# One matmul for both images' weighted sum, a projection in two column groups, and another order of a software-pipelined transformer kernel

## What was changed

`V` is one tile for both images. `attend` multiplies it with both images' exponentials at once, 24 matmuls of 98 columns for 48 of 49; of the result (each image's values with each image's weights) half is of use. It fills two banks. `normal_o` scales all of it into an `oT` of twice the size, and `project` runs one matmul per image, into output rows 0 to 63 and 64 to 111, with the zeros of `wp` dropping the other image's values. `sums` gets a bank pair of its own. All four engines that compute have another order, with other bank pairs and the waits that belong to them.

```diff
-        V = sb("V", [M2, 4, 2, P, HP, VW])
+        V = sb("V", [M2, 4, P, HP, VW])
...
-        oT = sb("oT", [RO, P, N])
+        oT = sb("oT", [RO, P, 2, N])
...
-        HOME = dict(ctr1=3, var1=3, qk=1, value=1, attend=2, project=2, ctr2=2, var2=3, up=0, upc=1, down=0, turn00=0, turn01=3, turn10=2, turn11=3)
+        HOME = dict(ctr1=0, var1=1, qk=1, value=3, attend=0, sums=1, project=2, ctr2=0, var2=2, up=3, upc=2, down=2, turn00=3, turn01=1, turn10=2, turn11=3)
...
             def normal_o(j):
                 dve.wait_ge(rb_done, gv(j, 1, 1))
+                dve.wait_ge(pv_mm, gv(j, 1, 1))
...
-                dve.tensor_tensor(flat(oT), home("attend")[0:RO, 0, 0:TOK], rb[:, :], ALU.mult).then_inc(oT_done, 1)
+                dve.tensor_tensor(oT[:, :, :, :], strided(home("attend")[0:RO, 0, 0:1], [[128, P], [N, 2], [1, N]]),
+                                  strided(rb[:, 0:1], [[N, P], [0, 2], [1, N]]), ALU.mult).then_inc(oT_done, 1)
...
                 for w in range(P):
-                    for i in range(2):
-                        for h in range(HP):
-                            last = mm(to[32 * h:32 * h + VW, 0, N * w:N * (w + 1)], V[:, j.mod(4), i, w, h, :],
-                                      E[:, j.mod(2), w, h, i, :], start=(i == 0), stop=(i == 1))
+                    for h in range(HP):
+                        last = mm(to[32 * h:32 * h + VW, w // 4, 128 * (w % 4):128 * (w % 4) + 2 * N].rearrange("p (i n) -> p i n", i=2),
+                                  V[:, j.mod(4), w, h, :],
+                                  E[:, j.mod(2), w, h, :, :], start=True, stop=True)
...
-                rolled = strided(oT[:, 0, 0:1], [[WIN, WIN], [N, P], [1, WIN]])
-                mm(home("project")[0:R, 0, 0:TOK], wp[:, j.t], rolled, start=True, stop=True).then_inc(proj_mm, 1)
+                for i, rows in ((0, slice(0, HI)), (1, slice(HI, R))):
+                    rolled = strided(oT[:, 0, i, 0:1], [[WIN, WIN], [2 * N, P], [1, WIN]])
+                    last = mm(home("project")[rows, 0, 0:TOK], wp[:, j.t, rows], rolled, start=True, stop=True)
+                last.then_inc(proj_mm, 1)
```

More of the change, by code:

```diff
@@ L465, in iteration @@
             def iteration(s0, s1, s2, s3, s4, s5, s6):
[L466 to L473, removed]
                 if s1:
                     spread_k(s1, 1)
-                if s3:
-                    less_maximum(s3, 0, 0)
+                if s0:
+                    spread_k(s0, 0)
+                if s1:
+                    less_maximum(s1, 0, 1)
+                if s1:
+                    less_maximum(s1, 1, 0)
+                if s1:
+                    less_maximum(s1, 1, 1)
+                if s1:
+                    less_maximum(s1, 0, 0)
             sweep(pool, iteration)
@@ L608, in iteration @@
                 if s5:
-                    hidden_c(s5)
+                    hidden_ab(s5)
                     normal_table()
+                if s3:
+                    exponentials(s3, 1, 1)
                 if s0:
@@ L614, in iteration @@
                     square2(s4)
+                if s0:
+                    inverse_std1(s0)
                 if s3:
                     exponentials(s3, 0, 0)
+                if s4:
+                    log_var2(s4)
+                if s4:
+                    inverse_std2(s4)
+                if s3:
+                    log_sums(s3)
+                if s3:
+                    inverse_sums(s3)
+                if s2:
+                    exponentials(s2, 1, 0)
+                if s2:
+                    exponentials(s2, 0, 1)
             sweep(act, iteration)
@@ L886, in iteration @@
                     evac_q(s1)
-                if s2:
-                    maxima(s2, 0, 0)
                 if s4:
                     residual1(s4)
-                if s3:
-                    maxima(s3, 1, 1)
+                if s2:
+                    add_bias(s2, 1, 1)
+                if s2:
+                    add_bias(s2, 1, 0)
+                if s2:
+                    maxima(s2, 1, 1)
+                if s2:
+                    maxima(s2, 1, 0)
                 if s5:
@@ L895, in iteration @@
                 if s1:
+                    add_bias(s1, 0, 1)
+                if s2:
+                    maxima(s2, 0, 0)
+                if s1:
+                    add_bias(s1, 0, 0)
+                if s4:
+                    normal2(s4)
+                if s1:
                     evac_va(s1)
+                if s0:
+                    normal1(s0)
+                if s1:
+                    maxima(s1, 0, 1)
                 if s1:
                     evac_vb(s1)
[L899 to L910, removed]
             sweep(dve, iteration)
@@ L1183, in iteration @@
                     elif s6:
-                        pe.wait_ge(x2_done, gv(s6, 1, 1))
+                        pe.wait_ge(hAB_done, gv(s6, 1, 1))
+                    up(s5)
+                if s0:
+                    if s4:
+                        pe.wait_ge(oT_done, gv(s4, 1, 1))
+                    elif s2:
+                        pe.wait_ge(bias_done[0][0], gv(s2, 1, 1))
+                    elif s5:
+                        pe.wait_ge(sq2_done, gv(s5, 1, 1))
                     elif s3:
                         pe.wait_ge(bias_done[1][0], gv(s3, 1, 1))
-                    if s2:
+                    elif s1:
+                        pe.wait_ge(sq1_done, gv(s1, 1, 1))
+                    center1(s0)
+                if s4:
+                    if s5:
+                        pe.wait_ge(hC_done, gv(s5, 1, 1))
+                    elif s3:
+                        pe.wait_ge(exp_done[1][0], gv(s3, 1, 1))
+                    elif s6:
+                        pe.wait_ge(x2_done, gv(s6, 1, 1))
+                    project(s4)
+                if s2:
+                    if s0:
+                        pe.wait_ge(sq1_done, gv(s0, 1, 1))
+                    elif s4:
+                        pe.wait_ge(oT_done, gv(s4, 1, 1))
+                    elif s2:
+                        pe.wait_ge(bias_done[0][0], gv(s2, 1, 1))
+                    elif s5:
+                        pe.wait_ge(sq2_done, gv(s5, 1, 1))
+                    elif s3:
+                        pe.wait_ge(bias_done[1][0], gv(s3, 1, 1))
+                    if s1:
+                        pe.wait_ge(q_done, gv(s1, 1, 1))
+                    elif s3:
+                        pe.wait_ge(exp_done[0][1], gv(s3, 1, 1))
+                    elif s4:
+                        pe.wait_ge(lo_done, gv(s4, 1, 1))
+                    elif s2:
                         pe.wait_ge(bias_done[0][1], gv(s2, 1, 1))
[L1189 to L1192, removed]
+                    ready()
                     scores(s2, 1)
@@ L1250, in iteration @@
                 if s0:
-                    if s0:
-                        pe.wait_ge(sq1_done, gv(s0, 1, 1))
+                    if s2:
+                        pe.wait_ge(bias_done[1][1], gv(s2, 1, 1))
+                    elif s1:
+                        pe.wait_ge(q_done, gv(s1, 1, 1))
                     elif s3:
                         pe.wait_ge(exp_done[0][1], gv(s3, 1, 1))
-                    elif s5:
-                        pe.wait_ge(va2_done, gv(s5, 1, 1))
                     elif s4:
-                        pe.wait_ge(exp_done[1][1], gv(s4, 1, 1))
-                    elif s1:
-                        pe.wait_ge(va1_done, gv(s1, 1, 1))
+                        pe.wait_ge(lo_done, gv(s4, 1, 1))
                     var1(s0)
-                if s5:
-                    down_c(s5)
                 if s4:
-                    if s4:
-                        pe.wait_ge(x1_done, gv(s4, 1, 1))
+                    if s2:
+                        pe.wait_ge(bias_done[1][0], gv(s2, 1, 1))
+                    elif s0:
+                        pe.wait_ge(sq1_done, gv(s0, 1, 1))
+                    elif s4:
+                        pe.wait_ge(oT_done, gv(s4, 1, 1))
                     elif s5:
@@ L1285, in iteration @@
                     turn_scores(s3, 0, 0)
-                if s3:
+                if s1:
+                    if s4:
+                        pe.wait_ge(sq2_done, gv(s4, 1, 1))
+                    elif s2:
+                        pe.wait_ge(bias_done[1][0], gv(s2, 1, 1))
+                    elif s0:
+                        pe.wait_ge(sq1_done, gv(s0, 1, 1))
                     if s0:
                         pe.wait_ge(va1_done, gv(s0, 1, 1))
+                    elif s2:
+                        pe.wait_ge(bias_done[1][1], gv(s2, 1, 1))
+                    elif s1:
+                        pe.wait_ge(q_done, gv(s1, 1, 1))
                     elif s3:
                         pe.wait_ge(exp_done[0][1], gv(s3, 1, 1))
-                    elif s5:
-                        pe.wait_ge(va2_done, gv(s5, 1, 1))
                     elif s4:
-                        pe.wait_ge(exp_done[1][1], gv(s4, 1, 1))
-                    turn_scores(s3, 1, 1)
```

(77 more changed lines are left out.)

118 lines of the change are left out of this document (25 added, 93 removed).

## The program it belongs to

```python
xn = layer_norm(x)                          # over 48 channels
q, k, v = windows(roll(xn)) @ qkv_w + qkv_b # 64 windows an image, 6 heads
attn = softmax(q * 8**-0.5 @ k.T + bias + mask)      # 49 x 49 a window and head
out = (attn @ v) @ proj_w + proj_b
x = x + roll_back(out)
x = x + gelu(layer_norm(x) @ w1 + b1) @ w2 + b2      # 48 -> 192 -> 48
```

## Baseline

| | before |
|---|---|
| time, median of 3 | 6106.42 us |
| profiled execution, its time / span | 6115.04 / 6113.2 us |
| TensorE matmul busy | 5627.0 us (92%), 132482 instructions |
| VectorE busy | 4339.7 us (71%) |
| ScalarE busy | 4046.7 us (66%) |
| GpSimd busy | 2757.1 us (45%) |
| mean granted TensorE clock | 0.955 |

### Profiler output for the unedited kernel

One profiled execution on the slowest core, in us unless ns is written; L12 is line 12 of the kernel. 1 busy time (PEld: TensorE's weight loads), 2 busy tenths in 40 slices (PEclk: granted clock), 3 DMA queues, 4 the chain that ended last, 5 costly groups with the idle time before them and its releaser, 6 DMA issues.

```text
span 6113.2 us, 308676 instructions
## 1 busy us (share of the span) xinstructions
PE 5627.0 (92%) x132482; PEld 3835.9 (63%) x132482; DVE 4339.7 (71%) x7753; ACT 4046.7 (66%) x6155; POOL 2757.1 (45%) x2457
## 2 busy tenths in 40 slices
PE   6799999999999999999999999999999999999987
PEld 3566666666666666666666666666666666666655
DVE  6677767777777777677777777767777677777764
ACT  0267766776777777676777677767776676677670
POOL 4344444444444444444444444444444444444430
PEclk7699989999999999999999999999999999999995
DMA  7201100111111111111111111111111111111108
GB/s 233 84 26 27 28 25 25 28 28 26 29 26 27 29 27 28 26 27 28 28 26 29 27 29 27 29 26 27 29 27 27 26 27 26 27 29 27 26 26 271
DMA packets 288668, 242.64 MB, mean 40 GB/s; under 512 B 43577, under 2 KB 282907, under 8 KB 287003
## 3 DMA queue, kind: packets, MB, share of 16 engines
q1 hardware_dynamic: 246802, 179.90, 11.1%
q0 software_dynamic: 8192, 22.49, 1.1%
q10 hardware_dynamic: 32282, 20.03, 1.1%
HBM read 112.93 MB, written 109.36 MB: 36 GB/s over the span
## 4 chain that ended last, share of the span: by engine, by line
PE 85%; issue 6%; DVE 6%; DMA 3%; ACTq 0%; ACT 0%; SPq 0%; DVEq 0%; POOL 0%
PE pA L1087 10%; PE pS L1062 10%; PE pA L1095 9%; PE pB L1012 6%; PE pS L1035 6%; PE pA L1104 6%; PE pS L1145 5%; PE pS L1074 5%; DVE S L762 5%; PE pS L1050 5%; PE pS L1124 4%; PE pB L1074 4%; PE pA L1074 4%; PE pB L1004 3%; PE pS L1155 2%
## 5 line engine op out<-in xcount | busy, mean ns | idle before, releaser
L463 POOL TENSOR_TENSOR S<-S,mx 113x588 f32<-113x588 f32 x1536 | 1805.3, 1186 | 746.8 <-DVE mx L775 734.9
L449 POOL TENSOR_TENSOR Kbd<-KT,headmask 128x588 f32<-128x588 f32 x768 | 896.7, 1168 | 2316.0 <-DVE KT L784 2315.0
L762 DVE TENSOR_TENSOR S<-pS,bias 113x588 f32<-113x588 f32 x1536 | 1112.2, 766 | 928.9 <-PE pS L1062 928.8
L775 DVE TENSOR_REDUCE mx<-S 113x12 f32<-113x588 f32 x1536 | 1167.9, 760 | 25.5
L1087 PE MATMUL pA<-E,V 113*32 113x49 f32 x36864 | 657.0, 209 | 147.8 <-issue 147.2
L1087 PEld LDWEIGHTS pA<-E,V 113*32 113x32 f32 x36864 | 586.7, 111 | 271.0 <-issue 271.0
L562 ACT ACTIVATE lo<-pA 96x392 f32<-96x392 f32 x384 | 189.1, 492 | 752.5 <-PE pA L1095 752.5
L558 ACT ACTIVATE E<-pB 113x588 f32<-113x588 f32 x768 | 507.3, 661 | 234.1 <-PE pB L1074 221.3
L1095 PE MATMUL pA<-E,keyones 113*32 113x392 f32 x4608 | 623.3, 507 | 32.2 <-issue 32.2
L1074 PE MATMUL pB<-ident,S 113*113 113x113 f32 x4608 | 632.0, 274 | 11.2 <-issue 10.8
L1062 PE MATMUL pS<-Kbd,Qt 24*49 24x147 f32 x24576 | 611.4, 297 | 17.1 <-issue 11.3
(11 more groups left out here) (131 smaller groups left out, 8827.8 us busy)
## 6 DMA issues: line engine op xcount, KB each, us to landing
xin<-xT SPq DMA_DIRECT2D x384, 98.0 KB, 2.0
xT<-xout SPq DMA_DIRECT2D x384, 98.0 KB, 1.9
xin<-xT SPq DMA_DIRECT2D x384, 73.5 KB, 1.9
xT<-xout SPq DMA_DIRECT2D x384, 73.5 KB, 2.0
xT<-cm POOLq DMA_DIRECT2D x128, 171.5 KB, 3.8
cm<-xT SPq DMA_DIRECT2D x128, 171.5 KB, 3.4
tm<-in_x SPq DMA_DIRECT2D x128, 147.0 KB
out<-tm ACTq DMA_DIRECT2D x128, 147.0 KB
```

What stands on the lines that cost most here:

```text
L449: return pool.tensor_tensor(y, x, m, ALU.mult)
L463: pool.tensor_tensor(s, s, m, ALU.subtract).then_inc(sub_done[half][wh], 1)
L762: dve.tensor_tensor(strided(S[:, b, w, 0, 0, 0:1], [[KEYS, 2], [2 * KEYS, 2 * HP], [1, N]]), strided(pS[0:M2, 2 * wh, 0:1], [[512, 2], [N, ...
L775: dve.tensor_reduce(m, s, AX.X, ALU.max).then_inc(mx_done[half][wh], 1)
```

## Expected

TensorE was taken to bound the kernel. Per step, 0.15 + 0.2 + 0.6 + 0.25 us came to 1.2 us, over 384 steps 460 us: 6106 - 460 = 5646, forecast 5650 us, 8 times in 10 between 5430 and 5900.

## Timing with the edit

The edit saved 4.3% of the run time.

The changed kernel took 5845.02 us, the median of 4 runs (5835.26 to 5865.72), beside 6116.45 us for the kernel before in the same runs: a ratio of 0.9566, with a 95% interval from 0.9523 to 0.9608. In a second comparison it took 5835.52 us against 6061.48 us, 0.9622 (0.9572 to 0.9672). The profiled execution has a span of 5840.0 us.

A forecast was written before the change was run, and what follows sets the result against it.

The forecast's parts named there:

- Pauses of issue: TensorE pauses on the weighted sum with only issue seen, 0.6 us per step; fewer instructions there take off 0.25 us.
- The wait for the banks: TensorE waits 0.94 us per step for the bias addition freeing the scores' banks; the new order takes off 0.6 us.
- The weighted sum and the projection: On TensorE, halving the weighted sum's matmuls takes off 0.15 us per step, the projection in two groups 0.2 us.
- On the other engines: VectorE, with about 0.4 us more for oT, and ScalarE stay ahead within a step of some 12.6 us.
- The price of the other outcome: Three or four new bank waits late by 0.78 us: step about 0.4 us longer, 6250 us; slower has chance 0.07.

The follow-up runs named there:

- the other kernel: The kernel before, in its old order, with the merged weighted sum and its projection, and 120 iterations in a loop body for 40: 5705.02 us, 0.946.

## Review

### Why the prediction was right in direction and range, and 195 us too low

Forecast was 5650 us (5430 to 5900), faster with a chance of 0.90; measured were 5845.02 us. The main cause of the gain is that the merged weighted sum takes 24 matmuls, which are 48 matmul instructions and 48 weight loads, off a long dense stretch of TensorE's queue, where its instructions had run out: in the loop the pauses at that place fell from 138.8 us to none. Put into the old order alone, with the projection that goes with it, the merge took the kernel to 0.9609 and 0.9517 of its time before, on two chips. The new order alone took it to 0.9903.

That the time fell into the range is in part luck. Of the 1.2 us a step that the forecast took off, 0.95 us were to come from the step in which nothing unusual happens (0.15 for the weighted sum, 0.2 for the projection, 0.6 for a wait), and that step gave 0.12; 0.25 us were to come from the pauses, and the steps over it gave 0.62. The two errors made up for each other in part.

**Pauses of issue: the mechanism was right, and it was sized too small.** The forecast took 0.25 us a step off for fewer instructions where TensorE paused for nothing that the profile shows. Over its undisturbed step (the 10th percentile of all steps) the mean step was longer by 1.16 us before and 0.54 us after: 0.62 us gained, 238 of the 280 us that the loop lost. The listed pauses are 0.66 and 0.28 us of this. The clock is another part: some of the pauses are followed by a stretch at half the clock, 204.8 us in all before and 119.5 us after, so some 42 us of the gain (an estimate, half of the difference). That the pauses are the supply of instructions rests on this. Of the 179 pauses of over 0.5 us in the loop before, 165 ended 1.2 to 1.6 us after the end of a packet of the queue that brings instructions (queue 8), and of the 57 after, 49 did; of moments taken at random 7% would. This queue moved 17.65 MB in 1077 packets before and 15.43 MB in 942 after, a fall by 13% where TensorE's instructions fell from 684 to 592 a step, 13% too. With the sum split again in the new order, the time went back to 0.9973 of before. With almost none of the kernel's own data moved, the pauses stayed (0.43 us a step over the undisturbed one). And six of them, 18.5 to 24 us in all, were the jumps back of the loop: with a loop body three times as long they were gone. The Trainium skill ("Runtime: NRT & Kernel Launch", section "Instruction fetch mechanics") says that instructions come in blocks of 16 KiB, 256 at a time; the 17.65 MB in 1077 packets agree with that size. The same section of the Trainium skill says that fetching is hidden by the pace of issue; here the measurement differs, with 0.28 to 0.66 us of listed pauses a step. The same section of the Trainium skill says that a jump breaks the sequential prefetch; the rows agree, with some 3 to 4 us a jump.

**The wait for the banks was misread; this is the step that failed.** The forecast put TensorE's wait for VectorE's bias addition at 0.94 us a step, the length of the pieces on the chain, and took 0.6 us off. A piece of a chain is as long as the other engine's operation, not as long as the wait. TensorE was at work on a group of transposes (turn01, L1074) for most of it, 3071.71 to 3072.56, where the bias addition ran from 3071.89 to 3072.67. The kernel before, TensorE's instructions in order of time:

```profile
3071.71 0.85 PE L1074 MATMUL pB<-ident,S 113*113 113x113 f32 x6
3072.80 0.56 PE L1035 MATMUL pS<-xn,wk 48*64 48x196 f32 x8 [0.25 <-DVE S L762]
```

So there was only 0.25 us a step to take (83.0 us in 338 waits). The new order did remove it.

**The new order cost about what it saved.** The undisturbed step went from 13.70 to 13.58 us only, though the wait was gone. The chain before has three groups of transposes in a row, of 0.78, 0.59 and 0.59 us; in the changed kernel all four took 0.73 to 0.78. For turn01 it was a wait for ScalarE to read the row sums' bank: with the bank pairs exchanged it took 0.59 us, and the kernel 0.9886 of the changed one's time. For the others the kind of group ahead is what differs: when the weighted sum was moved right behind the row sums, which use the array in the same way, it took 1.35 us for 1.48, and the second of two adjacent groups of transposes 0.61 for 0.78. The Trainium skill ("TensorEngine Tiling (Array Packing)", section "Key Properties") says that a change of the tiling mode drains TensorE; these 0.13 to 0.19 us agree. By the code the old order changes the tiling 11 times a step and the new one 12 times. With the merged sum in both, the old order was faster by 1.1% on one chip (5768.89 us against 5835.52): its mean step was 0.33 us over the undisturbed one, against 0.52, and it had 47.8 us at the lower clock, against 143.3. In the old order the dense stretch of scores, second variance and weighted sum was the one that the merge thinned out; in the new order scores, variance and value projection follow each other, and the merge leaves them as they are. That this is why is argued, not shown: when the value projection was moved away, the difference fell to 0.11 us, but the step was also longer by 0.74 us.

**The weighted sum and the projection gave nearly nothing.** The forecast took 0.15 us and 0.2 us a step. The weighted sum took 1.48 us for 1.53: both forms stream 2,352 columns (24 x 98 and 48 x 49), and half the instructions changed its time by 3% only. The projection took 0.83 for 0.90, and alone, in two groups, it left the kernel at 1.0018 of its time. The price was set by four matmuls of 48 rows side by side in 0.67 us, but these use two row groups as well, and the 96 rows of the projection don't allow that.

**On the other engines** the forecast held for VectorE: its busy time rose by a sixth, and no listed wait of TensorE is for it. For ScalarE it held but for the 0.15 us that turn01 waited for the row sums' bank.

**The price of the other outcome doesn't add up.** The forecast gave 6250 us if three or four new waits came late by 0.78 us each, and put that at 0.4 us a step. Three such waits are 2.3 us, which is 1.1 us more than the 1.2 us that it took off, so by its own numbers it would have been some 6540 us or more. No such wait came: after the change TensorE's listed waits for another engine are 1.0 us in the whole loop.

### What to carry to other kernels

A piece of the chain is an operation, not a wait: take the price of a wait from the list of waits or from the gap of the waiting engine, and compare the chain of an undisturbed step with the mean step before deciding what to attack. Here 1.16 of 14.85 us were in no chain of a normal step. Some long pauses of TensorE were also paid for a second time: in the kernel before, with 98 pauses of over 1 us, 18 stretches at the lower clock followed on one. Where a kernel issues many small matmuls, count instructions as well as columns: fewer and larger ones in a dense stretch gave 4 to 5%, at the same columns, and a loop body three times as long another 1.3% (0.6%, within the noise, on the other kernel), while a full reordering of all engines gave 1%, and cost 1.1% on top of the merge. Keep groups with the same tiling of the array together where no new wait comes of it (the one regrouping tried here lost 3.2% to new waits), and leave a group between a bank's last reader and its next writer.

### What was not expected of the hardware

- **TensorE's supply of instructions is a limit at this density.** About 46 weight loads and matmul instructions a microsecond (684 in 14.85 us) came with a mean step 1.16 us over the undisturbed one; 42 a microsecond (592 in 14.12 us), with 0.54 us. The pauses end 1.2 to 1.6 us behind an instruction packet. The same 592 came with 0.33 us in the old order and 0.52 in the new one, so the count alone doesn't set them.
- **A long loop body gave back more than its jumps.** With the six jumps (18.5 us) gone, the waits elsewhere in the loop fell from 62.4 to 30.4 us, and the time at the lower clock from 116.1 to 19.9 us.
- **VectorE's two products of SBUF operands took twice as long beside GpSimd.** The lines of the kernel before and after, from 3000 to 3160 us (busy, mean ns):

```profile
L862 DVE TENSOR_TENSOR xn<-x,rs 112x392 f32<-112x392 f32 x10 | 5.6, 559 | 0.0
L826 DVE TENSOR_TENSOR xn<-xin,rs 112x392 f32<-112x392 f32 x10 | 5.6, 557 | 0.0
```

```profile
L864 DVE TENSOR_TENSOR xn<-x,rs 112x392 f32<-112x392 f32 x12 | 13.1, 1091 | 0.0
L828 DVE TENSOR_TENSOR xn<-xin,rs 112x392 f32<-112x392 f32 x12 | 12.6, 1050 | 0.0
```

In the new order both fall together with a GpSimd operation, whose own time for `Kbd` is 1.49 us there and 1.17 us else. Of the 384 products of `x` after the change, the 382 that overlap one took 1.09 us and the two that don't 0.57 us; before, 383 of 384 overlap none, at 0.56 us. At 2 x 0.5 us a step, this is more than the doubled oT product (0.97 us for 0.55), and most of VectorE's rise. It stayed off the critical path.
